# Attention by pairs of heads, with scores as three half-array products and values in float32

**Profile.** How to read it: one execution, slowest core, us unless ns; L and a number is a source line. 1 busy time by engine, 2 the same in 40 slices (tenths; PEclk the granted TensorE clock), 3 DMA queues, 4 the chain that set the end, 5 groups by cost and what they waited for, 6 DMA issues and landing times.

```text
span 877.5 us, 11469 instructions
## 1 busy us (share of the span) xinstructions
PE 775.1 (88%) x3351; PEld 517.9 (59%) x3352; DVE 521.7 (59%) x1494; ACT 281.1 (32%) x578; POOL 155.3 (18%) x198
## 2 busy tenths in 40 slices
PE   4999998989989998979799999999998599999910
PEld 2555443666756676656577744677887256766700
DVE  4563336798989989898877534435445523333234
ACT  2212111352534444343345402323333123434300
POOL 5040003022130403040400042002021100000045
PEclk9999999999999999999799999999999559999965
DMA  9126000807162526253351091001015945343357
GB/s 296 8 44 241 1 0 1 295 1 251 46 210 87 182 104 198 98 160 137 105 191 49 1 357 47 1 0 72 1 73 192 377 184 187 109 135 114 131 163 235
DMA packets 48071, 111.61 MB, mean 127 GB/s; under 512 B 7066, under 2 KB 7082, under 8 KB 45584
## 3 DMA queue, kind: packets, MB, share of 16 engines
q1 hardware_dynamic: 43248, 91.41, 30.8%
q0 software_dynamic: 3616, 11.17, 4.0%
q10 hardware_dynamic: 1152, 8.39, 2.4%
HBM read 44.73 MB, written 58.54 MB: 118 GB/s over the span
## 4 chain that ended last, share of the span: by engine, by line
PE 70%; DVE 20%; issue 4%; POOL 2%; DMA 2%; ACT 2%; SPq 0%; DVEq 0%; POOLq 0%
PE bank L1110 8%; PE bank L1141 7%; PE bank L1272 7%; DVE arena L825 6%; PE bank L1218 6%; PE bank L1333 6%; PE bank L1169 6%; DVE p_lo L861 6%; PE bank L1346 5%; PE bank L1081 4%; PE bank L1152 4%; PE bank L1203 4%; DVE arena L827 3%; PE bank L1188 3%; PE bank L1185 3%
## 5 line engine op out<-in xcount | busy, mean ns | idle before, releaser
L657 ACT ACTIVATE p_hi<-bank 128x416 fp32r<-128x416 f32 (+1 forms) x240 | 123.8, 518 | 201.2 <-PE bank L1169 199.7
L861 DVE SCALAR_TENSOR_TENSOR p_lo<-bank,p_hi 128x416 fp32r<-128x416 f32 (+1 forms) x240 | 140.2, 586 | 40.7 <-ACT p_hi L657 39.7
L825 DVE TENSOR_SCALAR arena<-iota,arena 125x128 f16<-125x128 f16 x392 | 137.9, 352 | 37.0 <-PE bank L1081 34.8
L827 DVE TENSOR_SCALAR arena<-iota,arena 125x320 f16<-125x320 f16 x392 | 115.7, 295 | 0.0
L1169 PE MATMUL bank<-q_hi,k_hl 128*128 128x416 f32 (+1 forms) x240 | 114.9, 479 | 0.1
L1188 PE MATMUL bank<-p_lo,v_hl 128*128 128x416 f32 (+1 forms) x240 | 91.0, 379 | 21.6 <-DVE p_lo L861 21.2
L1110 PE MATMUL bank<-arena 128*128 128x512 f32 x200 | 103.0, 597 | 0.8 <-ACT arena L618 0.8
L1081 PE MATMUL bank<-arena 125*128 125x320 f16 x392 | 96.7, 311 | 5.8 <-issue 3.5
L1185 PE MATMUL bank<-p_hi,v_hl 128*128 128x416 f32 (+1 forms) x240 | 86.5, 360 | 0.0
L1169 PE MATMUL bank<-q_lo,k_hl 128*128 128x416 f32 (+1 forms) x240 | 86.1, 359 | 0.0
L1081 PEld LDWEIGHTS bank<-arena 125*128 125x128 f16 x392 | 34.4, 100 | 75.7 <-issue 53.2
(11 more groups left out here) (208 smaller groups left out, 1018.9 us busy)
## 6 DMA issues: line engine op xcount, KB each, us to landing
slots<-arena SPq DMA_DIRECT2D x6, 5376.0 KB, 19.3
slots<-arena SPq DMA_DIRECT2D x2, 5120.0 KB, 19.0
arena<-in_ew SPq DMA_DIRECT2D x8, 1024.0 KB, 10.7
arena<-in_ew ACTq DMA_DIRECT2D x8, 1024.0 KB, 13.2
arena<-slots SPq DMA_DIRECT2D x32, 256.0 KB, 2.8
slots<-arena SPq DMA_DIRECT2D x28, 256.0 KB, 2.1
arena<-in_gw SPq DMA_DIRECT2D x2, 2048.0 KB, 16.7
arena<-in_wqkv SPq DMA_DIRECT2D x3, 1024.0 KB, 14.2
```

Source lines behind the costliest of these rows:

```text
L657: act.activation(p_hi[0:kt, s % NPB, 0:n], bank[s % NQB][0:kt, 0:n], ACT.Relu).then_inc(p_hi_ready, 1)
L825: dve.tensor_scalar(ring[:, at_slot:at_slot + P], iota16[0:CE, 0:P], window_cols[:, i % WBUF, 1, k:k + 1], None, ALU.is_equal)
L827: dve.tensor_scalar(ring[:, at_slot + P:at_slot + OHW], iota16[0:CE, :], window_cols[:, i % WBUF, 0, k:k + 1], None, ALU.is_equal).then_in ...
L861: dve.scalar_tensor_tensor(out=p_lo[0:kt, s % NPB, 0:n], in0=bank[s % NQB][0:kt, 0:n], scalar=0.0, in1=p_hi[0:kt, s % NPB, 0:n].bitcast(f3 ...
```

**Starting point.**

| | before |
|---|---|
| time, median of 3 runs | 878.91 us (877.94 to 879.23) |
| the profiled execution: its time, its span | 879.67 us, 877.5 us |
| TensorE products busy (PE) | 775.1 us, 88% of the span |
| weight loads busy (PEld) | 517.9 us, 59% |
| VectorE busy (DVE) | 521.7 us, 59% |
| ScalarE busy (ACT) | 281.1 us, 32% |
| GpSimd busy (POOL) | 155.3 us, 18% |

**Computes.**

```python
xn = _layernorm(x, axis=-1)                               # x is 1250 x 512
...
neigh = jax.ops.segment_sum(msgs, dst, num_segments=feat.shape[0])
...
qkv = jnp.einsum('bnd,ed->bne', x, W_qkv)                 # 8 heads of 64
q = q * SCALE
qk = jnp.einsum('bhnd,bhmd->bhnm', q, k)
qk = jax.nn.relu(qk)
attn = jnp.einsum('bhnm,bhmd->bhnd', qk, v)
return jnp.einsum('bne,de->bnd', out, W_out) + b_out
```

**Modification.** A step handles a pair of heads, so there are 120 of them. GpSimd splits keys and queries of a pair once, in 128 partitions, with no copies between partitions. The scores are three products for each head (high by high, high by low, low by high), each over the 64 rows of its head, with `tile_position` (0, 0) and (64, 0), into two banks. ScalarE takes the Relu of the first head and VectorE that of the second, both in float32. The values are float32 and not split; each head's product writes its own 64 columns, with `tile_position` (0, 0) and (0, 64). TensorE issues the scores of two steps, then the graph's products of both, then the values of both. The Relu has two buffers in place of four, the ring of one-hots eight in place of six, and x stays in SBUF instead of being read a second time.

```diff
-        steps = [(h, b, t) for h in range(HEADS) for b in range(len(BLOCKS)) for t in range(NT)]
+        steps = [(p, b, t) for p in range(PAIRS) for b in range(len(BLOCKS)) for t in range(NT)]
...
-        EVERY = 6.7
+        EVERY = 3.35
...
+            def split_pair(p):
+
                 pool.wait_ge(proj_saved, 6 * (p + 1))
...
+                for hi, lo, of, ready in ((k_hi, k_lo, k_t, k_split), (q_hi, q_lo, q_t, q_split)):
+                    link(pool.tensor_copy(hi[p][:, :], of[:, p, :]))
+                    link(pool.tensor_tensor(lo[p][:, :], of[:, p, :], hi[p][:, :].bitcast(f32), ALU.subtract))
+                    pool.sem_inc(ready, 1)
...
-                act.activation(p_hi[0:kt, s % NPB, 0:n], bank[s % NQB][0:kt, 0:n], ACT.Relu).then_inc(p_hi_ready, 1)
...
+                act.activation(probs[0:kt, s % NPB, 0, 0:n], bank[2 * (s % 2)][0:kt, 0:n],
+                               ACT.Relu).then_inc(p0_ready, 1)
...
-                dve.scalar_tensor_tensor(out=p_lo[0:kt, s % NPB, 0:n], in0=bank[s % NQB][0:kt, 0:n], scalar=0.0,
-                                         in1=p_hi[0:kt, s % NPB, 0:n].bitcast(f32), op0=ALU.max,
-                                         op1=ALU.subtract).then_inc(p_lo_ready, 1)
...
+                dve.tensor_single_scalar(probs[0:kt, s % NPB, 1, 0:n], bank[2 * (s % 2) + 1][0:kt, 0:n], 0.0,
+                                         op=ALU.max).then_inc(p1_ready, 1)
+                if s % 2 == 1:
+                    for what in dve_after[NPRE + s - 1] + dve_after[NPRE + s]:
+                        do(*what)
...
-                for first, q in ((True, q_hi), (False, q_lo)):
-                    ins = pe.matmul(bank[s % NQB][0:kt, 0:n], k_hl[h % 2][:, t * P:t * P + kt], q[h % 2][:, o:o + n],
-                                    start=first, stop=not first)
...
+                terms = ((k_hi, q_hi), (k_hi, q_lo), (k_lo, q_hi))
+                for i, (k, q) in enumerate(terms):
+                    for a in range(2):
+                        half = slice(DH * a, DH * a + DH)
+                        ins = pe.matmul(bank[2 * (s % 2) + a][0:kt, 0:n], k[p][half, t * P:t * P + kt],
+                                        q[p][half, o:o + n], start=(i == 0), stop=(i == len(terms) - 1),
+                                        tile_position=(DH * a, 0), skip_group_check=True)
...
+                for a in range(2):
+                    h = 2 * p + a
+                    ins = pe.matmul(bank[AV][DH * a:DH * a + DH, 0:n], v_sb[0:kt, t, h * DH:h * DH + DH],
+                                    probs[0:kt, s % NPB, a, 0:n], start=(t == 0), stop=(t == NT - 1),
+                                    tile_position=(0, DH * a), skip_group_check=True)
+                ins.then_inc(av_step, 1)
+
+            for s in range(0, NS, 2):
+                scores(s)
+                scores(s + 1)
                 graph(NPRE + s)
...
+                graph(NPRE + s + 1)
+                values(s)
+                values(s + 1)
```

More of the change, by code:

```diff
@@ L47 @@
 WCOL = NT * WD
-RING = 6
+RING = 8
 WBUF = 4
@@ L111, in layer @@
         SET1 = 88416
-        PROBS = SET1 + SETB
-        NPB = 4
-        RSTB = RINGB + 6400
+        NPB = 2
+        RSTB = RINGB + 7680
         SPAREB = RSTB + 4 * D
         QT, KT, VT = 117408, 137408, 157888
+        K32, Q32, VAT = SET0, VT, SET1 + 8192
+        PROBS = SET0 + 4 * PAIRS * N
         xn = at(XN, [NT, D])
-        zeros = at(RINGB + 10240, [D])
+        zeros = at(RINGB + 10752, [D])
         a_t = at(A_T, [2, NT, P])
@@ L135, in layer @@
         rst_t = at(RSTT, [KD, NT * P])
[L137 to L142, removed]
+        probs = at(PROBS, [NPB, 2, BW])
         rst = at(RSTB, [D])
         spare = at(SPAREB, [OHW // 2], parts=CE).bitcast(f16)
[L145 to L149, removed]
+        o_t = at(QT, [PAIRS, N])
+        q_t, k_t = at(Q32, [PAIRS, N]), at(K32, [PAIRS, N])
+        q_hi, k_hi, q_lo, k_lo = ([split_tensor(f"{name}{p}", at_byte + 4 * N * p, [N]) for p in range(PAIRS)]
+                                  for name, at_byte in (("q_hi", QT), ("k_hi", KT), ("q_lo", Q32), ("k_lo", K32)))
+        v_sb = at(VAT, [NT, D])
+        w_qkv = at(SET1, [3, KD, D])
         WO, W2RAW, W1RAW, HHI = SET0, SET0 + 8192, SET0 + 24576, SET0 + 40960
@@ L155, in layer @@
         w2_lo = split_tensor("w2_lo", W2RAW, [KH, D])
-        def w2_hi(m):
-            return v_hl[:, m // 2, 4 * (m % 2):4 * (m % 2) + 4, :, :].rearrange("p a b c -> p (a b c)")
+        w2_hi = split_tensor("w2_hi", VT, [KH, D])
         HB = 3 * P
@@ L237, in layer @@
         bank = [ctx.enter_context(nc.psum_tensor(f"bank{i}", [P, 512], f32)) for i in range(8)]
-        NQB, AV, AW, NB = 3, 3, (5, 7), 6
+        AV, AW, NB = 4, (5, 7), 6
         x_in = [sem(f"x_in{i}") for i in range(LN_GROUPS)]
@@ L243, in layer @@
             sem(s) for s in ("edges_in", "bias_in", "b1_in", "rw_in", "rb_in", "b2_in", "eps_in"))
-        x_again = sem("x_again")
         wk_in, wq_in, wv_in, w1_in, w2_in, wo_in, eb1_in = (sem(s) for s in ("wk_in", "wq_in", "wv_in", "w1_in", "w2_in", "wo_in", "eb1_in"))
@@ L262, in layer @@
         neigh_ps, rst_ready, rstt_ps, rstt_saved = (sem(s) for s in ("neigh_ps", "rst_ready", "rstt_ps", "rstt_saved"))
[L263 to L267, removed]
+        qk_ps, p0_ready, p1_ready, av_step, av_saved = (
+            sem(s) for s in ("qk_ps", "p0_ready", "p1_ready", "av_step", "av_saved"))
+        v_saved = sem("v_saved")
+        q_split, k_split = sem("q_split"), sem("k_split")
         out_ps, out_added = sem("out_ps"), sem("out_added")
@@ L299, in layer @@
         NPROJ = len(projections)
-        steps = [(h, b, t) for h in range(HEADS) for b in range(len(BLOCKS)) for t in range(NT)]
+        steps = [(p, b, t) for p in range(PAIRS) for b in range(len(BLOCKS)) for t in range(NT)]
         NS = len(steps)
-        SPH = len(BLOCKS) * NT
+        NM = PAIRS * len(BLOCKS)
         NPRE = NPROJ + NT
         PREP, FROM, EARLY = 4, 8, 8
-        EVERY = 6.7
+        EVERY = 3.35
         pe_after, act_after, dve_after = ([[] for _ in range(NPRE + NS)] for _ in range(3))
@@ L313, in start, with used @@
             return FROM + w * (NPRE - FROM) / EARLY if w < EARLY else NPRE + (w - EARLY) * EVERY
+        def used(made):
+            return made + (2 if made >= NPRE - 1 else 1)
         for w in range(NW):
@@ L323, in layer @@
                 elif w % 2 == 1 and k == 0:
-                    pe_after[made + 1] += [("pair", w, k), ("spare", w - 1), held]
-                    act_after[made + (2 if made + 2 < NPRE else 4)].append(("window", w - 1))
+                    pe_after[used(made)] += [("pair", w, k), ("spare", w - 1), held]
+                    act_after[used(made) + 1].append(("window", w - 1))
                 else:
-                    pe_after[made + 1].append(("pair", w, k))
+                    pe_after[used(made)].append(("pair", w, k))
             if w % 2 == 1:
-                act_after[made + (2 if made + 2 < NPRE else 4)].append(("window", w))
+                act_after[used(made) + 1].append(("window", w))
             if w % WPG == WPG - 1:
@@ L332, in layer @@
                 for t in range(NT):
[L333 to L336, removed]
+                    pe_after[used(made) + 3 + t // 2].append(("sum", g, t))
+                dve_after[used(made) + 8].append(("sum", g))
+                pe_after[used(made) + 11].append(("turn", g))
+                act_after[used(made) + 12].append(("turn", g))
         block = ctx.enter_context(nc.Block())
@@ L349, in columns_of_w @@
             def columns_of_w(i, landed):
-                sp.dma_start(w_qkv[:, :, i * D:(i + 1) * D], wqkv[:, :, i * D:(i + 1) * D]).then_inc(landed, 16)
+                sp.dma_start(w_qkv[:, (i + 1) % 3, :, :], wqkv[:, :, i * D:(i + 1) * D]).then_inc(landed, 16)
             tiles_of_x(0)
@@ L363, in _ @@
                          allow_slow_non_contiguous=True).then_inc(eb1_in, 16)
[L365 to L372, removed]
+            sp.wait_ge(zeros_ready, 1)
+            for i, fill in enumerate(FILLS):
+                sp.wait_ge(qk_ps, 1 + i * NS // len(FILLS))
                 sp.dma_start(xs[fill.start:fill.stop, :].rearrange("(t p) d -> p t d", p=P),
                              zeros.unsqueeze(1).to_broadcast([P, len(fill) // P, D])).then_inc(zero_filled, 16)
-            sp.wait_ge(qk_ps, SPH * (HEADS - 1))
-            sp.dma_start(w_o[:, :, :], wo).then_inc(wo_in, 16)
+                if i == 5:
+                    sp.dma_start(w_o[:, :, :], wo).then_inc(wo_in, 16)
             def expert(e):
@@ L385, in _ @@
             sp.wait_ge(av_step, NS)
-            sp.dma_start(xr[:, 0:9, :], xv).then_inc(x_again, 16)
-            sp.wait_ge(xpad_ready, 2)
-            sp.dma_start(xr[0:LAST, NT - 1, :], x[(NT - 1) * P:N, :]).then_inc(x_again, 16)
             sp.dma_start(w1[:, :, :], gw1).then_inc(w1_in, 16)
@@ L551, in spare_window @@
```

(111 more changed lines are left out.)

13 lines of the change are left out of this document (removed).

**Outcome.** Run time went down by 4.4%.

The kernel after takes 839.63 us (839.25 to 841.39, 4 runs) against 878.42 us (877.84 to 879.23, 4 runs): ratio 0.9562, interval 0.9545 to 0.9578, so 38.8 us less.

A forecast was written before the change was run, and what follows sets the result against it. It took the stretch from first to last score as bound by TensorE with VectorE close behind, and summed 878.9 - 30 (products) + 29 (shape changes) - 22 (wait) = 856 us, range 834 to 915 us.

The forecast's parts named there:

- -30 us for products: TensorE, scores and values: 1.27 us instead of 1.52 us if halves overlap, 0.25 us less in each of 120 steps.
- +29 us for changes of the array's shape: TensorE, about three changes in two steps: if each empties the array, 0.16 x 3 x 60 = 29 us given back.
- -22 us for TensorE's waits: TensorE's 21.6 us idle ahead of the p_lo product, taken as gone.
- The cause given, that VectorE halves its own work: VectorE's 140.2 us on p_lo halves as ScalarE takes one head's Relu, so the 21.6 us wait goes.
- What comes ahead of the stage, counted as nothing: Before the first score at 146.3 us: the change was said to act from first to last score; no term here.
- The forecast of slower, weight loads of the two halves one after another: TensorE's scores take 6 x 0.19 = 1.14 us, a step 0.32 us more: 924 us; chance of slower 0.32.

**Why the prediction was right, and where a term of it was mis-sized.**

The prediction was 856 us, in 834 to 915 us, faster; 839.63 us was measured. Its sum was -30 us for products, +29 us for changes of the array's shape (half rows, whole array, half columns), -22 us for TensorE's waits. The stage below is the stretch from the first score product to the last, 356.5 us before and 310.9 us after.

The main cause of the 38.8 us is that TensorE in the stage no longer waits for VectorE, and the larger part of that wait came from GpSimd. In the kernel before, GpSimd's splitting of keys and queries ran between the attention steps; while one subtraction of 2.87 us ran, a one-hot of VectorE took 2.83 instead of 0.24 us, the p_lo behind it came late, TensorE stood for 2.59 us, and its granted clock then fell to 0.50, the 1.2 GHz level. With the subtractions of six heads left out of the old kernel, and those of the other two given equal operands, it took 854.23 instead of 877.19 us: 23.0 us. With p_lo cut to 64 of 416 columns alone it took 865.39 us: 11.8 us. With both it took 840.38 instead of 878.59 us, the time of the kernel after with all of the old products. That the kernel after gains in the same way is read from its trace, where TensorE waits 1.6 us ahead of the values instead of 21.6 us; no run moved GpSimd's splits and left the rest.

In spans the account is 877.5 - 36.0 (waits, as the old kernel without them shows) - 9.6 (what else the stage lost) + 6.6 (ahead of the stage) + 1.1 (behind it) = 839.6 us.

- **The wait, mis-sized at 22 us.** This is the term that failed in size. It was read as the idle time ahead of one product, 21.6 us. The subtractions left out and p_lo cut together shortened the old kernel's stage by 36.0 us (356.5 to 320.5 us). That idle row left out other idle time in the stage (27.8 us in all, 7.7 us in that run), and time in which TensorE was busy at the lower clock (mean granted 0.97, then 0.99). And it hides a part of each wait: a product is recorded with 0.35 us though the next one starts 0.19 us after it, so the first 0.16 us of a wait do not show in its row. The row of the same products' weight loads, in the kernel before, is nearer to the 36.0 us (39 waits for p_lo, where the products show 17):

```profile
L1188 PEld LDWEIGHTS bank<-p_lo,v_hl 128*128 128x128 f32 x240 | 46.6, 194 | 35.2 <-DVE p_lo L861 34.1
```

  In the run without the subtractions and with p_lo cut it is 6.5 us. The cause given, that VectorE halves its own work (140.2 us of p_lo, 69.1 us of Relu after), is the smaller part; GpSimd's subtractions were not in the sum at all.
- **Products, -30 us.** The halves overlap as supposed: the products of both heads start together, and the next two 0.19 us later. With both heads on one half the kernel took 918.54 us, and the stage grew by 69.9 us.
- **Changes of shape, +29 us.** About right: with one step at a time on TensorE instead of two, and so twice as many changes, the stage was 25.2 us longer, about 0.14 us a change against the 0.16 us supposed. Of the Trainium skill, TensorEngine Tiling (Array Packing), Key Properties, says that changing the tiling mode drains TensorE; this case's trace agrees, with 25.2 us for some 180 changes.
- **Net of the two, -1 us.** The stage of the kernel after is 9.6 us shorter than that of the old products without the waits (310.9 and 320.5 us). Of this, 1.6 us is less idle time (7.7 and 6.1 us) and an estimated 3 us the clock (mean granted 0.99 and 1.00 over some 320 us), so that an estimated 5 us is left to products and changes. With 25 us for the changes the products gave an estimated 30 us, as forecast.
- **What comes ahead of the stage, counted as nothing.** It took 6.6 us more. GpSimd now splits a whole pair before it makes the columns from which VectorE builds the first one-hots. The timeline of the kernel after, one row each of GpSimd, VectorE and TensorE, shows it:

```profile
50.63 2.82 POOL L477 TENSOR_TENSOR q_lo<-arena,q_hi 128x1250 fp32r<-128x1250 f32 x1
...
55.22 0.26 DVE L802 TENSOR_SCALAR arena<-iota,arena 125x128 f16<-125x128 f16 x1 [9.35 <-POOLq L491]
...
55.74 0.45 PE L1040 MATMUL bank<-arena 125*128 125x320 f16 x1 [2.81 <-DVE arena L804]
```

VectorE waits 9.35 us for those columns (1.74 us before), and TensorE 2.81 us for VectorE; from 56 to 64 us the mean granted clock is 0.64, which costs an estimated 8 x 0.36 = 2.9 us. That is 5.7 of the 6.6 us; the rest is within the 2 us by which four kernels with the same work up to the stage differ in its start (150.8 to 152.9 us). No run tried whether the order of the split is the whole cause.

That the forecast is no more than 16 us off is in part luck: it counted 8.6 us too little for what else the stage lost and left out 7.7 us outside the stage, and the two nearly cancel. What remains is the 14 us by which the wait was mis-sized.

The forecast of slower, weight loads of the two halves one after another, did not happen: a step's scores stayed at three times 0.19 us.

**What to carry to other kernels.**

An idle row names the engine that came last, not the reason it was late: look for instructions of that engine that last far beyond their usual time, and for what ran beside them on another engine. Before paying for a new scheme of products, relieve the old one of its waits as a trial; here leaving two pieces of work out of the old kernel gave the same time as the change, and GpSimd's subtractions alone were worth more (23.0 us) than what else the stage lost (9.6 us). What another place for the splits would have given the old products was not tried. Halves of the array paid here because they overlap and because their shape changes seldom: with both heads on one half the kernel took 918.54 us, and one step at a time instead of two cost 25.7 us.

**What the runs showed of the hardware.**

- A one-hot of VectorE, on float16 in SBUF (0.24 us), lasted until the GpSimd instruction beside it ended: 1.08 us beside a cast of 1.23 us, 2.83 us beside a subtraction of 2.87 us. The p_lo instruction, which reads PSUM and SBUF, kept its 0.58 us beside a cast (425.17 us) and beside a subtraction (426.52 us). Of the Trainium skill, SBUF — State Buffer, Who interferes with whom, says that VectorE in its two-port modes shares a port pair with GpSimd and that whoever issues first has it for the whole instruction; the trace agrees with the whole-instruction hold, 2.83 us instead of 0.24 us. Which mode VectorE was in is not seen in a trace.
- The same p_lo instruction was held when both of its inputs lay in SBUF. Where p_lo was cut and the subtractions left out, the first p_lo read p_hi twice and began 0.10 us behind a subtraction of 2.31 us:

```profile
148.80 2.66 DVE L864 SCALAR_TENSOR_TENSOR p_lo<-p_hi 128x418 fp32r<-128x418 f32 x1
```

  It took 2.66 us, and 0.58 to 0.59 us in the three steps behind it, where no subtraction ran.
- The kernel after still pays such holds. From 400 to 428 us GpSimd adds x and the bias, in 20 additions of about 1.3 us, and one-hots last as long (VectorE, timeline after):

```profile
408.60 1.31 DVE L802 TENSOR_SCALAR arena<-iota,arena 125x128 f16<-125x128 f16 x1
410.04 1.25 DVE L802 TENSOR_SCALAR arena<-iota,arena 125x128 f16<-125x128 f16 x1
```

  TensorE was busy for 24.95 of the 30 us from 400 to 430 us there (9.24, 8.52 and 7.19 us of 10). Its idle 5.05 us there are most of the 6.1 us that are left in the stage.
- GpSimd takes as long over 128 partitions as over 64: 2.82 and 2.87 us for 1250 columns. Splitting a pair at once halves its work.
- TensorE ran the two heads' products side by side even when the program had all three of one head ahead of the other's (842.30 us against 839.63 us).
